# A two-layer transformer kernel on one core: the causal mask added by four 64x64 quarters of TensorE's array, and new places of the steps

## The chip, the core and the metric

The kernel runs on one core of one Trainium2 chip. A core has TensorE (PE, matrix multiplication; its weight loads are listed apart as PEld), VectorE (DVE), ScalarE (ACT), GpSimd (POOL) and SyncE (SP), which here only issues DMAs. Each engine runs its own instructions in order and waits for the others by semaphores. The metric is the device time of one execution in microseconds (us).

## What is computed

Two layers over 16 sequences of 256 tokens, 128 channels each. The first layer is causal attention (16 heads of 64, 4 key/value heads, rotary embedding) and a feed-forward part whose hidden layer is squared ReLU followed by a spike count. The second is an RWKV-like recurrence, a gated feed-forward part and a product with a Fourier matrix. The part that the change touches is the mask ahead of the softmax:

```
q = (hidden_states @ Wq).reshape(b, s, H, D).transpose(0, 2, 1, 3)
k = (hidden_states @ Wk).reshape(b, s, HKV, D).transpose(0, 2, 1, 3)
q = _apply_rope(q, cos, sin)
k = _apply_rope(k, cos, sin)
scores = jnp.einsum('bkgqd,bkpd->bkgqp', qg, k) * scale
causal = jnp.tril(jnp.ones((s, s), dtype=bool))
scores = jnp.where(causal, scores, jnp.float32(-1e+30))
probs = jax.nn.softmax(scores, axis=-1)
out = jnp.einsum('bkgqp,bkpd->bkgqd', probs, v).reshape(b, H, s, D)
```

## The kernel before

The 4096 tokens are cut into 8 chunks of 512 (two sequences). Attention of a chunk is cut into 24 units of 512 score columns, always taken in pairs: unit u (lane 0) and u+1 (lane 1) are two heads whose 64 channels lie in the lower and the upper 64 partitions. A unit of the first 128 queries holds 4 heads by 128 keys, one of the second 128 queries holds 2 heads by 256 keys. So a chunk has 12 pairs: 4 with 512 columns under the mask in each lane, and 8 with 256.

A pair goes through these steps. `score` (PE, L612) multiplies both lanes at once, each on half of the array's rows, into the banks s_bank0 and s_bank1. Then, still in `score`, two bf16 matmuls (L617), one for each lane, add the mask: the identity as weights, the mask as moving data, the whole array. `top` (DVE, L953) takes the row maximum, `exps` (ACT, L793) the exponentials and their sums, `rden` (DVE) the reciprocals, `norm` (POOL, L1171) scales, `turn` (PE, L629) transposes, `copy` (ACT, L809) empties the bank, `weigh` (PE, L647) multiplies by V, each lane on half of the array's columns, both into the one o_bank, and `leave` (ACT) empties that. The scores of the next pair wait until `exps` has read both units of this one, since there are two score banks.

Between them stand the steps of the rest: `xnT`, `rope0` to `rope4`, `V`, `fc`, `y` of the coming sequences, `att` (L594), and for the chunks before `x1t`, `zT`, `zhT`, `k`, `v`, `r`, `wkv0` to `wkv7`, `x2`, `x2t`, `gT`, `kk`, `gr`, `kv`, `my`, `fin`. In which order each engine has them is fixed by tables of numbers: every step has a place, in units, and an engine's steps are sorted by place. LAGS, EACH_SEQUENCE and EACH_CHUNK hold the places of the repeated part, HEAD those of the first chunk that differ, TAIL those of the end, where the last chunk is cut in halves (`@0`, `@1`). The program is a start, chunks 0 and 1, a loop over chunks 2 to 6, the last chunk and a tail.

`warm0` to `warm7` are matmuls of the identity into a score bank (L564) whose result nobody reads. WARM says how many. They stand at the end of the start (`warm6`, `warm7`) and in the tail.

Of the kernel before, what the change touches and what calls it, by code (L numbers as in the profile page):

```python
# [43 lines left out]
for b_ in range(NB):  # L44
    for t_ in range(2):
        for g_ in range(2):
# [30 lines left out]
    PE: {"xnT": 2.11, "rope0": 2.95, "rope1": 3.13, "rope2": 5.27, "V": 5.89, "rope3": 6.14, "fc0": 7.5,  # L77
          "rope4": 7.97, "fc1": 9.75, "y": 10.56},
    ACTS: {"lna": 0.89, "xnT": 1.54, "V": 5.25, "fc0": 6.95, "fc1": 8.57, "y": 11.13},
    DVE: {"ln": 0.16, "xnT": 2, "rope0": 3.61, "rope1": 4.59, "rope2": 5.95, "rope3": 6.97, "rope4": 8.17},  # L80
    POOL: {"ln": 0.14, "rope0": 3.96, "rope1": 4.59, "rope2": 7.16, "rope3": 7.17, "fc0": 7.17, "rope4": 8.22,
          "fc1": 9.75},
# [2 lines left out]
EACH_CHUNK = {
    PE: {"att0/0": 24.32, "att1/0": 24.91, "att0/1": 30.07, "att1/1": 30.28, "x1t": 32.57, "zhT": 37.92,
          "zT": 40.16, "k": 42.2, "v": 45.31, "r": 45.93, "my": 46.26, "x2": 52.15, "x2t": 53.26, "gT": 57.78,
          "kk0": 59.82, "kk1": 60.37, "kk2": 61.93, "gr": 61.99, "kk3": 63.07, "kv0": 64.37, "kv1": 64.85},
    ACTS: {"x1t": 31.99, "x1n": 35.59, "zhT": 37.5, "zT": 39.96, "v": 44.97, "wkv2": 45.97, "r": 47.27,
          "x2": 51.35, "x2t": 51.59, "x2n": 54.26, "gT": 58, "kk0": 58.71, "kk1": 59.95, "kk2": 61.85, "gr": 61.85,  # L90
          "kk3": 62.36},
    DVE: {"lif0": 12.89, "lif1": 17.31, "xadd": 17.94, "x1/0": 25.57, "x1/1": 31.58, "x1s": 32.9, "mix": 38.9,
          "wkv0": 43.91, "wkv1": 45.19, "my": 47.58, "wkv3": 47.64, "wkv4": 48.2, "wkv6": 49.63, "wkv5": 50.16,
          "wkv7": 51.21, "x2s": 53.17, "gmix": 58.96, "kv1": 65.18, "fin": 69.55},
    POOL: {"x1s": 34.7, "diff": 37.02, "wkv2": 46.05, "wkv4": 48.92, "fx": 53.73, "x2s": 55.02, "gT": 58,
          "kk0": 59.11, "kk1": 60.37, "kk2": 61.8, "kk3": 63},
    SP: {"cm": 0, "fin": 69.22},
}
HEAD = {
    PE: {"xnT/0": -10.95, "rope0/0": -6.58, "rope1/0": -6.02, "V/0": -4.84, "rope2/0": -4.77, "rope3/0": -4.73,  # L100
          "rope4/0": -3.45, "warm6": -0.54, "warm7": -0.31, "fc0/0": 0.37, "fc1/0": 1.83, "y/0": 6.22,
          "dft0": 7.57, "dft1": 8.12, "dft2": 13.29},
    ACTS: {"lna/0": -9.47, "xnT/0": -8.88, "V/0": -7.61, "fc0/0": 0.51, "fc1/0": 0.92, "y/0": 5.96, "dft0": 6.53,
          "dft1": 9.24, "dft2": 13.63},
    DVE: {"ln/0": -18.39, "cut0": -13.85, "cut1": -9.98, "xnT/0": -9.72, "rope0/0": -8.1, "rope1/0": -7.39,
          "rope2/0": -4.83, "rope3/0": -4.71, "rope4/0": -2.96, "cut2": -2.47, "cut3": -1.21},
    POOL: {"ln/0": -13.28, "rope0/0": -9.16, "rope1/0": -6.37, "rope2/0": -5.18, "rope3/0": -2.8, "rope4/0": -2.46,
          "fc0/0": 1.44, "fc1/0": 2.1},
    SP: {"load0": -11.35, "load1": 2.73, "load3": 4.29, "load4": 13.47, "load2": 18},
}  # L110
# [1167 lines left out]
```

## Time and profile before

| | us |
|---|---|
| median of 3 runs | 731.57 (730.88 to 732.97) |
| the profiled execution | 733.5 |
| its span, from the first to the last instruction | 731.7 |
| TensorE busy in the span | 677.4 (93%) |
| ScalarE / VectorE / GpSimd busy | 504.9 / 497.3 / 484.6 |
| mean granted TensorE clock | 0.981 of 2.4 GHz |

The views give busy time, starts and durations of groups of instructions, and the idle time ahead of them with the engine that ended it. A matmul's end is modelled and overlaps the next one's start, so what a matmul costs is read from start to start. One fp32 matmul leaves two records, one bf16 matmul one.

### The profile page before, as it was taken

What the parts mean: (1) busy time and instruction counts of PE and PEld (TensorE: products, weight loads), DVE (VectorE), ACT (ScalarE), POOL (GpSimd) and SP (SyncE); (2) the same over time, 40 slices, a digit from 0 to 9 for tenths busy, and PEclk for the clock granted to TensorE, in tenths of its full rate; (3) what the DMA queues carried; (4) which work ended last, traced back from release to release, by engine and by line L of the source; (5) the groups of instructions that cost most, each with busy time, mean ns of one, the idle gap of its engine ahead of it and who ended that gap; (6) DMA issues with size and microseconds to landing.
All of it is one profiled execution on the core that took longest, in us unless ns stands there. A gap on an engine that the chain in (4) does not pass through costs nothing. (4 is left out here: it accounts for less than half of the span.)

```text
span 731.7 us, 15238 instructions
## 1 busy us (share of the span) xinstructions
PE 677.4 (93%) x4416; PEld 472.1 (65%) x4416; DVE 497.3 (68%) x1211; ACT 504.9 (69%) x1619; POOL 484.6 (66%) x476
## 2 busy tenths in 40 slices
PE   5699999899999999999999999999999999997865
PEld 5576677567756667567756667567756776455454
DVE  6355755588658785778658785688658775585662
ACT  1358776878697767967697767967796768874413
POOL 3266846586877678766877678766777678455444
PEclk9789999899999999999999999999999999999998
DMA  4322303020201211030201211030201211000000
GB/s 129 98 76 56 99 26 81 1 73 23 58 24 34 76 29 50 0 87 21 57 22 39 69 29 50 4 96 8 57 22 43 65 31 44 2 15 1 0 15 15
DMA packets 35464, 31.51 MB, mean 43 GB/s; under 512 B 6112, under 2 KB 32480, under 8 KB 35424
## 3 DMA queue, kind: packets, MB, share of 16 engines
q1 hardware_dynamic: 35424, 31.03, 15.7%
q8 instruction: 19, 0.31, 0.2%
q14 instruction: 21, 0.17, 0.1%
HBM read 7.94 MB, written 2.10 MB: 14 GB/s over the span
## 5 line engine op out<-in xcount | busy, mean ns | idle before, releaser
L1171 POOL TENSOR_TENSOR probs<-probs,rden 128x512 f32<-128x512 f32 x192 | 205.6, 1080 | 110.0 <-DVE rden L1010 109.6
L793 ACT ACTIVATE probs<-s_bank,negmax 128x256 f32<-128x256 f32 (+1 forms) x512 | 207.7, 426 | 49.6 <-DVE negmax L953 49.6
L953 DVE TENSOR_REDUCE negmax<-s_bank 128x2 f32<-128x512 f32 (+1 forms) x192 | 123.4, 684 | 110.5 <-PE s_bank L617 110.5
L809 ACT ACTIVATE probsT<-t_bank 128x512 f32<-128x512 f32 x192 | 113.5, 617 | 40.1 <-PE t_bank L629 40.1
L612 PE MATMUL s_bank<-k_rot,q_rot 64*128 64x256 f32 (+1 forms) x1024 | 112.3, 350 | 10.2 <-ACT probs L793 6.3
L629 PE MATMUL t_bank<-ident,probs 128*128 128x128 f32 x768 | 114.4, 276 | 4.9 <-POOL probs L1171 4.8
L612 PEld LDWEIGHTS s_bank<-k_rot,q_rot 64*128 64x128 f32 x1024 | 77.6, 192 | 62.4 <-issue 44.1
L1178 POOL TENSOR_TENSOR direct<-direct,crossed 128x512 f32<-128x512 f32 x80 | 101.9, 1283 | 21.0 <-DVE crossed L1028 20.7
L629 PEld LDWEIGHTS t_bank<-ident,probs 128*128 128x128 f32 x768 | 90.4, 141 | 34.9 <-issue 16.7
L793 ACT ACTIVATION_READ_ACCUMULATOR probs<-s_bank,negmax 128x1 f32 x512 | 108.6, 212 | 0.0
L647 PE MATMUL o_bank<-probsT,v_sb 128*64 128x256 f32 (+1 forms) x640 | 104.6, 440 | 0.0
L1027 DVE TENSOR_TENSOR direct<-w_bank,rot 128x512 f32<-128x512 f32 x80 | 54.2, 678 | 22.8 <-PE w_bank L574 21.9
L1156 POOL TENSOR_TENSOR small<-small,m_half 128x2 f32<-128x2 f32 (+2 forms) x34 | 39.9, 1173 | 43.8 <-DVE small L940 43.1
L594 PE MATMUL w_bank<-o_T,wo 128*128 128x256 f32 x256 | 59.1, 380 | 0.1
L647 PEld LDWEIGHTS o_bank<-probsT,v_sb 128*64 128x64 f32 x640 | 37.7, 137 | 29.7 <-issue 14.7
L818 ACT ACTIVATE o_T<-o_bank 128x512 f32<-128x512 f32 x64 | 39.0, 610 | 22.9 <-PE o_bank L647 22.8
L1028 DVE TENSOR_TENSOR crossed<-w_bank,rot 128x512 f32<-128x512 f32 x80 | 54.3, 679 | 0.0
L594 PEld LDWEIGHTS w_bank<-o_T,wo 128*128 128x128 f32 x256 | 47.5, 190 | 6.7 <-issue 0.3
L1218 POOL TENSOR_TENSOR hid<-hid 128x512 f32<-128x512 f32 (+1 forms) x36 | 36.6, 1021 | 16.9 <-ACT hid L898 16.9
L617 PE MATMUL s_bank<-maskb,identb 128*128 128x256 bf16 (+1 forms) x192 | 45.4, 318 | 0.0
L572 PE MATMUL w_bank<-xnT,wq_upper 128*128 128x256 f32 x128 | 42.6, 333 | 0.0
L1010 DVE RECIPROCAL rden<-den 128x2 f32<-128x2 f32 (+1 forms) x192 | 28.1, 159 | 20.5 <-ACT probs L793 19.2
(157 smaller groups left out, 1256.1 us busy)
## 6 DMA issues: line engine op xcount, KB each, us to landing
q_rot<-direct SPq DMA_DIRECT2D x256, 64.0 KB, 2.0
k_rot<-direct SPq DMA_DIRECT2D x64, 64.0 KB, 2.0
x_tok<-in_x_rows SPq DMA_DIRECT2D x16, 128.0 KB, 2.5
x_cm<-in_x_cols SPq DMA_DIRECT2D x8, 256.0 KB, 3.1
out_cols<-fin SPq DMA_DIRECT2D x7, 256.0 KB, 2.1
o_T<-in_wq SPq DMA_DIRECT2D x1, 512.0 KB, 3.8
wo<-in_wo SPq DMA_DIRECT2D x1, 512.0 KB, 3.9
rot<-in_rot SPq DMA_DIRECT2D x1, 384.0 KB, 4.7
```

What stands on the lines that cost most here:

```text
L594: ins = mm(w[:, cols], lhsT[:, f, :], rhs[:, f, cols], start=(f == 0), stop=(f == n - 1))
L612: mm(s_bank[(u + lane) % S_BUFS][:, i * nk:(i + 1) * nk], q, k_rot[rows, G, b * S:b * S + nk], start=(i == 0), stop=False, skip_group_chec ...
L617: mm(diag, identb[:], maskb[:].unsqueeze(1).broadcast_to([P, n, P]), start=False, stop=True, skip_group_check=True).then_inc(s_done, 1)
L629: ins = tr(t_bank[u % T_BUFS][:, dst * P:(dst + 1) * P], probs[:, u % P_BUFS, src * P:(src + 1) * P], W["ident"][:])
L647: ins = mm(o_bank[lane * D:lane * D + D, at * P:at * P + n], v_sb[:, b * 2 + kt, head:head + D], probsT[:, (u - 1 + lane) % PT_BUFS, kt * ...
L793: ins = act_fn(p[:, i, :], s[:, i, :], ACT.Exp, bias=negmax[:, u % S_BUFS, i:i + 1], accum_out=den[:, u % P_BUFS, i:i + 1])
L809: act_fn(probsT[:, u % PT_BUFS, :], t_bank[u % T_BUFS][:], ACT.Copy).then_inc(pt_done, 1)
L953: nc.vector.tensor_reduce(negmax[:, u % S_BUFS, 0:n], heads(s_bank[u % S_BUFS], n), AX_X, ALU.max, negate=True).then_inc(negmax_done, 1)
L1027: tt(direct[i % NR][:], w, W["rot"][:, 0, :].unsqueeze(1).broadcast_to([P, 2, S]), ALU.mult).then_inc(rope_prod, 1)
L1028: tt(crossed[i % 2][:, ::-1, :], w, W["rot"][:, 1:3, :], ALU.mult).then_inc(rope_prod, 1)
L1171: tt(p, p, rden[:, u % P_BUFS, 0:n].unsqueeze(2).broadcast_to([P, n, 512 // n]), ALU.mult).then_inc(normed_p, 1)
L1178: tt(direct[i % NR][:], direct[i % NR][:], crossed[i % 2][:], ALU.add).then_inc(rope_done, 2)
```

## The change

The mask gets a second copy, turned by 64 rows, and `score` adds it by four matmuls in place of two. Each contracts 64 rows and writes 64 partitions, so each uses one quarter of the array: lane 0 the two quarters on the diagonal, lane 1 the two others. The semaphore s_done becomes one for each lane, with two increments for each pair; `top` and POOL's `rope0` wait accordingly. All tables of places have new numbers, and WARM has other counts. Nothing else is changed.

```diff
-WARM = {"warm0": 24, "warm1": 2, "warm2": 13, "warm3": 15, "warm4": 2, "warm5": 1, "warm6": 11, "warm7": 15}
+WARM = {"warm0": 10, "warm1": 1, "warm2": 8, "warm3": 7, "warm4": 8, "warm5": 1, "warm6": 3, "warm7": 1}
...
+LOWER, UPPER = slice(0, P // 2), slice(P // 2, P)
...
-        identb, maskb = sb("identb", [P, P], BF16), sb("maskb", [P, P], BF16)
+        identb, maskb = sb("identb", [P, P], BF16), sb("maskb", [P, 2, P], BF16)
...
                 for lane in range(2):
                     diag = heads(s_bank[(u + lane) % S_BUFS], n)[:, :, nk - P:nk]
-                    mm(diag, identb[:], maskb[:].unsqueeze(1).broadcast_to([P, n, P]), start=False, stop=True,
-                       skip_group_check=True).then_inc(s_done, 1)
+                    for rows, other in ((LOWER, UPPER), (UPPER, LOWER)):
+                        mm(diag[other if lane else rows], identb[rows, rows],
+                           maskb[rows, lane, :].unsqueeze(1).broadcast_to([P // 2, n, P]), start=False, stop=True,
+                           skip_group_check=True).then_inc(s_done[lane], 1)
...
-                dve.wait_ge(s_done, it.count(chunk, NU, u + 1))
+                dve.wait_ge(s_done[u % 2], it.count(chunk, NU, u - u % 2 + 2))
...
-    PE: {"weigh": (-2.92, 5.005, 4.93, 3.51), "score": (0.01, 0.01, 0.01, 0.01), "turn": (3.08, 2.33, 2.99, 2.91)},
+    PE: {"weigh": (-3.31, 5.005, 5.005, 3.37), "score": (0.01, 0.01, 0.01, 0.01), "turn": (3.29, 2.54, 2.99, 2.72)},
...
+    mask = np.where(k > q, NEG, 0.0)
+    return {"rot": rot, "ident": np.eye(P), "mask": np.stack([mask, np.roll(mask, P // 2, axis=0)], axis=1), "dft": dft}
```

How the places move instructions is shown at three places. The line numbers of the changed kernel are a few higher (L612 becomes L613, L617 L620, L629 L633, L647 L651).

First TensorE in the loop, from the scores of pair 12 to those of pair 14. Before:

```order
L612 MATMUL s_bank<-k_rot,q_rot 128x128 x8
L617 MATMUL s_bank<-maskb,identb 128x512 x2
L568 MATMUL w_bank<-gmixed,f_wk 128x512
L629 MATMUL t_bank<-ident,probs 128x128 x8
L557 MATMUL w_bank<-ident,zh_tok 128x128 x4
L647 MATMUL o_bank<-probsT,v_sb 64x256 x4
L568 MATMUL w_bank<-gmixed,f_wk 128x512
L568 MATMUL w_bank<-gmixed,f_wr 128x512
L612 MATMUL s_bank<-k_rot,q_rot 128x128 x8
L617 MATMUL s_bank<-maskb,identb 128x512 x2
```

The same place of the changed kernel:

```order
L613 MATMUL s_bank<-k_rot,q_rot 128x128 x8
L620 MATMUL s_bank<-maskb,identb 64x512 x4
L569 MATMUL w_bank<-gmixed,f_wk 128x512
L558 MATMUL w_bank<-ident,zh_tok 128x128 x4
L633 MATMUL t_bank<-ident,probs 128x128 x4
L569 MATMUL w_bank<-gmixed,f_wk 128x512
L633 MATMUL t_bank<-ident,probs 128x128 x4
L569 MATMUL w_bank<-gmixed,f_wr 128x512
L651 MATMUL o_bank<-probsT,v_sb 64x256 x4
L613 MATMUL s_bank<-k_rot,q_rot 128x128 x8
L620 MATMUL s_bank<-maskb,identb 64x512 x4
```

The weighing (o_bank) has moved from the middle of the full-array matmuls to directly ahead of the next scores; another weighing, ahead of pair 22, has moved in the same way.

Second TensorE in the tail, around the transposes of the last half's x2 (x_sb). Before:

```order
L729 MATMUL w_bank<-xn1T,short 128x256
L731 MATMUL w_bank<-rwkv,a_wo 128x256
L564 MATMUL s_bank<-ident 128x128 x15
L557 MATMUL w_bank<-ident,x_sb 128x128 x2
L557 MATMUL w_bank<-ident,g_tok 128x128 x2
L564 MATMUL s_bank<-ident 128x128 x2
```

The same place of the changed kernel:

```order
L565 MATMUL s_bank<-ident 128x128 x7
L733 MATMUL w_bank<-xn1T,short 128x256
L735 MATMUL w_bank<-rwkv,a_wo 128x256
L558 MATMUL w_bank<-ident,x_sb 128x128 x2
L558 MATMUL w_bank<-ident,g_tok 128x128 x2
L565 MATMUL s_bank<-ident 128x128 x8
```

`warm3` was between `x2@1` and `x2t@1` with 15 matmuls; it is now ahead of `x2@1` with 7, and `warm4` has 8 in place of 2.

Third VectorE in the tail, from `wkv3@0` (b_pad) to the reciprocals of the first half. Before:

```order
L1087 SCALAR_TENSOR_TENSOR b_pad<-exps 128x256
L1090 SCALAR_TENSOR_TENSOR a_pad<-exps,gap_s 128x256
L1121 SCALAR_TENSOR_TENSOR gate<-gate,w_bank 128x512
L1051 SCALAR_TENSOR_TENSOR mixed<-diff,vecs,h_pad 128x256 x3
L1061 SCALAR_TENSOR_TENSOR p_pad<-decay,w_bank 128x256
L1078 TENSOR_SCALAR exps<-gap_y 128x256 x2
L1078 TENSOR_SCALAR exps<-gap_s 128x256 x2
L1130 SCALAR_TENSOR_TENSOR fin<-gate,fin 128x512
L1095 TENSOR_TENSOR quot<-exps,b_pad 128x256
L1097 TENSOR_TENSOR quot<-quot,exps 128x256
L1101 RECIPROCAL quot<-quot 128x128 x2
```

The same place of the changed kernel:

```order
L1055 SCALAR_TENSOR_TENSOR mixed<-diff,vecs,h_pad 128x256 x3
L1091 SCALAR_TENSOR_TENSOR b_pad<-exps 128x256
L1094 SCALAR_TENSOR_TENSOR a_pad<-exps,gap_s 128x256
L1125 SCALAR_TENSOR_TENSOR gate<-gate,w_bank 128x512
L1065 SCALAR_TENSOR_TENSOR p_pad<-decay,w_bank 128x256
L1134 SCALAR_TENSOR_TENSOR fin<-gate,fin 128x512
L1099 TENSOR_TENSOR quot<-exps,b_pad 128x256
L1101 TENSOR_TENSOR quot<-quot,exps 128x256
L1105 RECIPROCAL quot<-quot 128x128
L1082 TENSOR_SCALAR exps<-gap_y 128x256 x2
L1082 TENSOR_SCALAR exps<-gap_s 128x256 x2
L1105 RECIPROCAL quot<-quot 128x128
```

`mix@1` (mixed) has moved ahead of `wkv3@0`, and `wkv1@1` (exps, the arguments of the last half's exponentials) behind `fin`, `wkv4@0` (quot) and one of the two reciprocals.

## Rows read from the trace of the kernel before

**Rows 1.** The page's first part: busy us (share of the span) xinstructions.

```profile
PE 677.4 (93%) x4416; PEld 472.1 (65%) x4416; DVE 497.3 (68%) x1211; ACT 504.9 (69%) x1619; POOL 484.6 (66%) x476
```

**Rows 2.** Stretches, one loop pass: busy us of each engine, granted clock, DMA share, GB/s.

```profile
327.30:409.20 81.90, 80.23 (x529) 54.67 (x528) 60.53 (x145) 62.49 (x201) 60.27 (x58) 1.00 0.15 42
```

**Rows 3.** Waits in that pass: us in total, times, longest.

```profile
PE s_bank L612 <- ACT probs L793: 0.3, 1, 0.3
...
PEld s_bank L612 <- ACT probs L793: 2.6, 4, 0.9
```

**Rows 4.** The page's costliest groups, the mask matmuls: count, busy us, mean ns.

```profile
L617 PE MATMUL s_bank<-maskb,identb 128*128 128x256 bf16 (+1 forms) x192 | 45.4, 318 | 0.0
```

**Rows 5.** TensorE in order of time in that pass: start us, us, instruction, count.

```profile
327.26 1.14 PE L612 MATMUL s_bank<-k_rot,q_rot 64*128 64x256 f32 x8
328.32 0.39 PE L617 MATMUL s_bank<-maskb,identb 128*128 128x256 bf16 x2
328.55 1.02 PE L568 MATMUL w_bank<-xn1T,m_fft 128*128 128x512 f32 x2
329.51 1.08 PE L647 MATMUL o_bank<-probsT,v_sb 128*64 128x256 f32 x8
330.52 2.00 PE L594 MATMUL w_bank<-hid,wproj 128*128 128x256 f32 x8
332.35 1.04 PE L629 MATMUL t_bank<-ident,probs 128*128 128x128 f32 x8
...
368.22 0.39 PE L617 MATMUL s_bank<-maskb,identb 128*128 128x256 bf16 x2
368.55 1.08 PE L647 MATMUL o_bank<-probsT,v_sb 128*64 128x256 f32 x8
...
374.31 0.61 PE L617 MATMUL s_bank<-maskb,identb 128*128 128x512 bf16 x2
374.75 1.02 PE L568 MATMUL w_bank<-gmixed,f_wk 128*128 128x512 f32 x2
```

**Rows 6.** TensorE in order of time at the start of the program.

```profile
15.64 5.97 PE L564 MATMUL s_bank<-ident 128*128 128x128 f32 x52
22.66 1.16 PE L612 MATMUL s_bank<-k_rot,q_rot 64*128 64x128 f32 x16 [1.05 <-DMA q_rot<-direct]
...
28.25 2.08 PE L612 MATMUL s_bank<-k_rot,q_rot 64*128 64x128 f32 x16 [2.47 <-DMA q_rot<-direct]
```

**Rows 7.** The stretch from 20 to 40 us, columns as in rows 2.

```profile
20.00:40.00 20.00, 13.11 (x87) 10.65 (x85) 7.57 (x24) 8.51 (x38) 7.44 (x9) 0.69 0.30 82
```

**Rows 8.** The chain that ended last, in order of time: start us, us, what.

```profile
707.31 1.22 PE w_bank L731 x2
708.53 4.29 PE s_bank L564 x30
712.81 0.23 PE w_bank L557 x2
...
718.18 3.91 PE w_bank L568 x12
...
729.08 0.42 DVE fin L1130
```

**Rows 9.** ScalarE in the tail, the copy between them.

```profile
708.56 0.38 ACT L886 ACTIVATE x_sb<-w_bank 128x256 f32<-128x256 f32 x1 [5.49 <-PE w_bank L731]
```

**Rows 10.** VectorE in order of time in the tail.

```profile
689.71 0.69 DVE L1087 TENSOR_TENSOR_SCAN b_pad<-exps 128x256 f32<-128x256 f32 x1 [1.98 <-issue]
...
691.48 1.27 DVE L1051 SCALAR_TENSOR_TENSOR mixed<-diff,vecs,h_pad 128x256 f32<-128x256 f32 x3
...
695.26 0.68 DVE L1130 SCALAR_TENSOR_TENSOR fin<-gate,fin 128x512 f32<-128x512 f32 x1
...
696.78 1.76 DVE L1101 RECIPROCAL quot<-quot 128x128 f32<-128x128 f32 x2
```

**Rows 11.** The last stretch, columns as in rows 2.

```profile
715.00:731.70 16.70, 10.63 (x40) 7.82 (x40) 4.03 (x11) 5.05 (x13) 6.81 (x11) 0.87 0.05 16
```

More of the change, by code:

```diff
@@ L69 @@
 LAGS = {
-    PE: {"weigh": (-2.92, 5.005, 4.93, 3.51), "score": (0.01, 0.01, 0.01, 0.01), "turn": (3.08, 2.33, 2.99, 2.91)},
-    ACTS: {"exps": (-0.05, -0.56, 0.14, -0.63), "copy": (3.02, 2.02, 2.59, 2.53), "leave": (14.28, 4.2, 10.83, 3.65)},
-    DVE: {"top": (-0, -1, 0.64, -0.33), "rden": (1.31, 1.15, 1.79, 0.83)},
-    POOL: {"norm": (0.43, 0.85, 1.53, 1.04)},
+    PE: {"weigh": (-3.31, 5.005, 5.005, 3.37), "score": (0.01, 0.01, 0.01, 0.01), "turn": (3.29, 2.54, 2.99, 2.72)},
+    ACTS: {"exps": (-0.11, -0.8, 0.1, -0.82), "copy": (2.47, 1.68, 2.27, 2.41), "leave": (12.28, 4.51, 8.54, 3.28)},
+    DVE: {"top": (-0.11, -1.06, 0.44, -0.55), "rden": (0.86, 0.82, 1.6, 0.84)},
+    POOL: {"norm": (0.55, 1.01, 1.34, 0.85)},
     SP: {},
@@ L76 @@
 EACH_SEQUENCE = {
[L77 to L82, printed above, removed]
@@ L83 @@
-    SP: {"ln": 0.13, "rope0": 4.28, "rope1": 4.52, "rope2": 5.44, "rope3": 6.79, "rope4": 7.98},
+    PE: {"xnT": 2.33, "rope0": 3.1, "rope1": 3.17, "rope2": 5.03, "V": 5.33, "rope3": 6.57, "fc0": 7.64,
+          "rope4": 7.8, "fc1": 9.6, "y": 11.2},
+    ACTS: {"lna": 1.19, "xnT": 1.62, "V": 5.63, "fc0": 6.47, "fc1": 8.88, "y": 10.65},
+    DVE: {"ln": 0.14, "xnT": 2.18, "rope0": 3.64, "rope1": 4.08, "rope2": 5.93, "rope3": 6.8, "rope4": 8.38},
+    POOL: {"ln": 0.2, "rope0": 3.6, "rope1": 5.72, "rope2": 5.92, "fc0": 7.38, "rope3": 8.22, "rope4": 8.27,
+          "fc1": 9.4},
@@ L84 @@
+    SP: {"ln": 0.07, "rope0": 1.77, "rope1": 4.54, "rope2": 5.33, "rope3": 7.71, "rope4": 8.26},
 }
 EACH_CHUNK = {
[L86 to L97, printed above, removed]
+    PE: {"att0/0": 24.85, "att1/0": 24.98, "att0/1": 30.47, "att1/1": 31.35, "x1t": 32.26, "zhT": 36.54,
+          "zT": 40.15, "k": 42.81, "v": 45.75, "r": 45.81, "my": 46.17, "x2": 51.65, "x2t": 52.84, "gT": 57.48,
+          "kk0": 59.36, "kk1": 60.43, "kk2": 61.27, "gr": 61.95, "kk3": 62.7, "kv0": 64.75, "kv1": 65.06},
@@ new lines @@
+    ACTS: {"x1t": 31.65, "x1n": 35.43, "zhT": 36.28, "zT": 40.05, "v": 45.36, "wkv2": 45.67, "r": 46.7,
+          "x2": 51.48, "x2t": 51.9, "x2n": 52.95, "gT": 58.09, "kk0": 59.26, "kk1": 59.72, "kk2": 61.46,
+          "gr": 61.47, "kk3": 62.24},
+    DVE: {"lif0": 12.31, "lif1": 16.8, "xadd": 17.71, "x1/0": 24.22, "x1/1": 32.04, "x1s": 33.01, "mix": 38.82,
+          "wkv0": 44.32, "wkv1": 45.38, "my": 47.34, "wkv3": 47.57, "wkv4": 48.16, "wkv6": 48.54, "wkv5": 50.2,
+          "wkv7": 50.31, "x2s": 53.27, "gmix": 59.4, "kv1": 65.06, "fin": 69.95},
@@ L98 @@
+    POOL: {"x1s": 34.02, "diff": 36.93, "wkv2": 47.29, "wkv4": 48.2, "x2s": 52.39, "fx": 54.28, "gT": 57.61,
+          "kk0": 58.95, "kk1": 60.87, "kk2": 61.2, "kk3": 62.51},
+    SP: {"cm": 0, "fin": 71.59},
 }
 HEAD = {
[L100 to L109, printed above, removed]
+    PE: {"xnT/0": -9.72, "rope0/0": -9.1, "rope1/0": -5, "rope2/0": -4.04, "rope3/0": -3.05, "V/0": -3.04,
+          "rope4/0": -2.98, "warm7": -2.34, "warm6": -1.96, "fc0/0": 0.97, "fc1/0": 1.59, "y/0": 4.01,
+          "dft0": 7.11, "dft1": 9.87, "dft2": 10.21},
@@ new lines @@
+    ACTS: {"lna/0": -13.34, "xnT/0": -7.75, "V/0": -4.64, "fc0/0": 0.94, "fc1/0": 1.48, "y/0": 3.2, "dft0": 6.98,
+          "dft1": 9.04, "dft2": 11.22},
+    DVE: {"ln/0": -18.5, "cut0": -13.45, "xnT/0": -12, "cut1": -10.24, "rope0/0": -6.16, "rope1/0": -3.77,
+          "rope2/0": -3.29, "rope3/0": -2.97, "cut2": -2.91, "rope4/0": -0.13, "cut3": -0.04},
+    POOL: {"ln/0": -18.47, "rope0/0": -13.28, "rope1/0": -10.69, "rope2/0": -6.74, "rope3/0": -4.24,
+          "rope4/0": 0.04, "fc0/0": 1.63, "fc1/0": 2.43},
@@ L138 @@
-    SP: {"fin": 19.49, "fin@0": 44.87, "fin@1": 51.79},
+    PE: {"x1t@0": 4.27, "x2": 4.48, "x2t": 5.54, "gT": 9.01, "x1t@1": 9.42, "warm0": 9.75, "zhT@0": 15.16,
[7 rows of a table added]
+    ACTS: {"x1t@0": 3.59, "x2": 4.66, "x2t": 4.86, "x1n@0": 5.53, "x2n": 6, "gT": 8.45, "zhT@0": 8.52,
[6 rows of a table added]
+    DVE: {"wkv6": 0.71, "wkv5": 0.93, "wkv7": 2.52, "x1s@0": 4.07, "x2s": 4.43, "gmix": 9.08, "x1s@1": 11.5,
[5 rows of a table added]
+    POOL: {"fx": 1.98, "x1s@0": 5.71, "x2s": 7.02, "gT": 8.36, "x1s@1": 12.62, "diff@0": 14.49, "kk0": 16.05,
[4 rows of a table added]
+    SP: {"fin": 19.3, "fin@0": 46.26, "fin@1": 48.62},
@@ L333 @@
 EARLY = [("ident", [P, P]), ("wk", [P, 1, 2, P]), ("wq", [P, PAIRS // 2, 2, P]), ("rot", [P, 3, S]), ("wv", [P, HKV * D]),
-         ("mask", [P, P]), ("wfc", [P, F]), ("wproj", [P, NF, P])]
+         ("mask", [P, 2, P]), ("wfc", [P, F]), ("wproj", [P, NF, P])]
 LATE = [("vecs", [P, 12]), ("wo", [P, PAIRS, P]), ("dft", [P, 5, P]), ("w_re", [P, P]), ("w_im", [P, P]),
@@ L1175, in program @@
                         if name == "rope0":
-                            wait(pool, s_done, it.count(chunk, NU, (b + 1) * HALF, -1))
+                            for lane in range(2):
+                                wait(pool, s_done[lane], it.count(chunk, NU, (b + 1) * HALF, -1))
                         tt(direct[i % NR][:], direct[i % NR][:], crossed[i % 2][:], ALU.add).then_inc(rope_done, 2)
```

8 lines of the change are left out of this document (2 added, 6 removed), and 44 rows, old and new, of the table TAIL.

## The prediction, made blind

> **What bounds the kernel now.** I read the page's first part, then the stretches of one loop pass, then the waits in it, and last TensorE in order of time. The page says that TensorE is busy for 677.4 of 731.7 us and the others for some 500 [rows 1]. The reader is to see that this isn't an average over unlike stages: a loop pass takes 81.90 us, and TensorE is busy for 80.23 of them at full clock, ScalarE for 62.49 at most of the rest [rows 2]. The waits then show what little is left: the longest kind at the matrix itself is 0.3 us in a pass, and the weight loads of the scores wait 4 times for exponentials, 2.6 us in all [rows 3]. So in the loop, five of the eight chunks, TensorE's own work sets the time, and in 4 of 12 pairs it comes close to a second limit, the exponentials of the pair before. At both ends it is otherwise. At the start, the first two groups of scores wait for DMAs of rotated queries [rows 6]. In the tail, the end is set by a chain of small steps over all engines, with TensorE's matmuls as links of it [rows 8].
>
> A busy TensorE isn't one at its peak, so costs are taken from start to start. A mask pair of 256 columns followed by a full-array matmul costs 328.55 - 328.32 = 0.23 us, one of 512 columns 374.75 - 374.31 = 0.44; followed by a matmul on half of the columns it costs 368.55 - 368.22 = 0.33 [rows 5]. So to go from one shape of the array to another costs 0.10 us, and to stay in one costs nothing.
>
> **The change part by part.** *The mask in quarters.* Two halves of the array do run at once in this trace. Eight records of 256 columns take 1.83 us on the full array (330.52 to 332.35), 1.01 us where pairs use halves of the columns (329.51 to 330.52), and 1.06 us where pairs use halves of the rows (327.26 to 328.32) [rows 5]. The columns' halves even write one bank, o_bank. Four quarters at once is not in the trace. Its bounds are these. If all four run together, a pair of lanes costs one stream in place of two, and 0.115 or 0.22 us is saved. If only two run together, it costs two streams as now, and nothing is saved. If none do, it costs four. I take all four together, since the halves of both kinds do, and the four quarters overlap neither in the array nor in the partitions of a bank.
>
> A chunk has 8 pairs with 256 columns and 4 with 512 (192 mask matmuls, two for each of 96 pairs [rows 4]). Saved: 8 x 0.115 + 4 x 0.22 = 1.80 us.
>
> Against it stands the shape. Before, the mask had the full array's shape, and so had what followed it in 11 of 12 pairs; the one change of shape was ahead of the mask. Now there is one ahead of it and one behind it: 11 x 0.10 = 1.10 us more. The trace has no change out of a quarter; 0.10 is what each kind here costs, and 0 and 0.20 are the bounds I keep for it.
>
> *TensorE's order in the loop.* Two weighings in each chunk now stand directly ahead of scores, in place of between full-array matmuls. Each spares one change of shape: 0.20 us less. Sum for a chunk: -1.80 + 1.10 - 0.20 = -0.90 us, for eight chunks -7.2.
>
> *What of that is kept.* A shorter mask doesn't end the exponentials sooner: lane 0's mask ends when it did, and lane 1's exponentials follow lane 0's on ScalarE. Where the next scores wait for them, TensorE only waits longer. That is 4 of 12 pairs [rows 3], so I count two thirds: -4.8 us. The other moves of the loop, on ScalarE, VectorE, GpSimd and SyncE, change the neighbours of steps that have slack (none of these engines is busy over 63 of 82 us); I take 0 for them, with what the waits of rows 3 could give or cost, half a us a chunk, as bounds: 4 us either way. The second semaphore of `top` and of `rope0` costs nothing while TensorE is the one waited for; the mask's larger load and its cast lie in the wait for the DMAs of rows 6.
>
> *The start.* 26 identity matmuls (52 records, 5.97 us) become 4. They lie in the wait for the queries: they end at 21.6, and the scores start at 22.66 when the DMA lands [rows 6]. So taking them away saves nothing by itself. But the first scores took 1.16 us for what took 2.08 after a wait, when the stretch was at half clock for part (0.69 in the mean) [rows 6, 7]. With TensorE idle from about 16.4 to 22.6 us, the first scores would come at half clock: 0.92 us, and the first matmuls behind them as much again. The next scores wait 2.47 us for a DMA anyway, and this hides most. I take +0.5, with 0 and +2.5 as bounds.
>
> *The tail.* Of the chain, 4.29 us are `warm3`, 30 records between the last half's x2 and its transpose [rows 8]. The order now has it ahead of x2, where TensorE waits for VectorE. What it hid then comes out: the copy x_sb, done at 708.56 + 0.38 = 708.94, or 0.41 after x2 [rows 9]. So -4.29 + 0.41 = -3.9. Against it, `wkv1@1` now runs behind `fin`, `wkv4@0` and one reciprocal: from 695.26 to 696.78, and half of 1.76, together 2.4 us later; `mix@1` has left its place ahead of that (691.48, 1.27) for a wait of 1.98 us [rows 10]. Net +1.1 for the exponentials of the last half, which GpSimd and VectorE wait for in the chain. At the very end both gates now come ahead of both `fin`, and one of 0.42 us [rows 8] stands ahead of the last: +0.4. A `kk` moved ahead of `gr` gives as much back: -0.4.
>
> Then the clock. 57 identity matmuls in the tail become 35, and even before, the last 16.70 us had a mean of 0.87, so 4.3 us of them were at the half of 2.4 GHz [rows 11]. The chain has long matmul links there, such as 3.91 us [rows 8]. I take one more us, with 0 and +4 as bounds. The tail: -3.9 + 1.1 + 0.4 - 0.4 + 1.0 = -1.8.
>
> **The sum.** -4.8 + 0.5 - 1.8 = -6.1 us. The profiled execution took 733.5 (span 731.7), so 727.4 by it; it lies 1.9 over the median of the runs, 731.57, and by the median the changed kernel takes 725.5.
>
> **The rivals.** *Two quarters at a time.* The streams take as long as before, and what is left in the loop is the changes of shape, 8 x (1.10 - 0.20) = +7.2 us on an engine that sets the time; with the start and the tail +5.9: 737.5, slower. For it speaks that no row shows four; against it, that both kinds of halves do run together. It decides from the point where a pair of 256 columns costs, up to the matmul behind it, more than now and its twelfth of the 0.20 us spared elsewhere: 0.23 + 0.02 = 0.25 us.
>
> *The two halves of a lane in turn.* Lane 0's two quarters are on different rows and write the same bank. If such two can't run at once, the order (lane 0 lower, upper, lane 1 lower, upper) leaves three streams, since only the middle two overlap: +1.80 where the forecast has -1.80, so +2.7 us a chunk, 21.6 in all, less 1.3 for the ends: 752. Rows 5 show different columns in one bank at once, but not different rows; rows on halves have a bank each. The Trainium skill ("TensorEngine Tiling (Array Packing)", Restrictions and Gotchas) says that different row tiles cannot access the same PSUM bank simultaneously, which is this rival. Its page "PSUM — Partial Sum Buffer" says in its terms that different quadrants of one bank may be accessed at the same time, which is the forecast. By the first the sum would be 752, by the second 725.5.
>
> *The gain goes into waits.* More than a third of the pairs could meet the exponentials once TensorE is ahead, and the tail's clock could fall further (+3). Then the loop gives about 1.5 and the ends give nothing: 730, no change that can be told. For it speak the four waits of rows 3, against it that they are short.
>
> *The new places give more.* If the waits of rows 3 shrink as well, by 1 us a pass, and the tail's clock holds: 717.
>
> **How the numbers follow.** Forecast, 719 to 729.3: 0.56. Waits eat it, within 0.3% of 731.57 (some 2.2 us, about what a measurement of this kernel can tell from no change): 0.15. Two at a time: 0.12. Halves in turn: 0.08. More than forecast: 0.09. Faster 0.56 + 0.09 = 0.65, same 0.15, slower 0.20. The range has to hold all but 0.2: it leaves out the 0.08 at 752 and part of the 0.09, and reaches from 718 to 738.
>
> **What would show it.** Mask pairs in the changed trace: from the first quarter to the matmul behind them 0.21 us for 256 columns and 0.32 for 512, with the shape's 0.10 in it; near 0.33 and 0.54, two run at a time; near 0.45 and 0.75, halves in turn. A loop pass of about 81.3 us, with waits of the scores' weight loads for exponentials above 2.6 us. The first scores at over 1.16 us. In the tail, no identity matmuls on the chain between x2 and its transpose, and the exponentials of the last half about a us later against the first half's. I am wrong if the pass isn't shorter, or if the ends move by more than the passes do.

## The result, and the profile after

The changed kernel takes 715.83 us at the median of 4 runs (713.44 to 716.46), the kernel before 732.27 beside it: ratio 0.977, 95% interval 0.974 to 0.980, or 16.4 us less. The forecast was 725.5 with a range from 718 to 738. The execution profiled after is the fastest of its four (713.44 us, span 711.6), so the traces differ by 20.1 us of span and the medians by 16.4.

Between the first scores of each chunk and of the next, the 20.1 us divide thus (my sums over the starts of scores in both traces): the start up to the first scores 0.2, the first two chunks 146.9 to 140.1, the five loop passes 81.87 to 80.38 each, the last chunk 70.75 to 69.0, and from the last scores to the end 82.0 to 78.1. In the first two chunks, the trace of before has a stretch of 6.8 us at half clock (137 to 144 us) that the one after has not. It cost some 1.3 us: chunk 1 takes 75.3 us there and 74.0 in kernel 3 below, which has the same places in that chunk and no such stretch.

The page's first part (busy us, share of the span, instructions), which answers to [rows 1]:

```profile
PE 655.0 (92%) x4520; PEld 453.3 (64%) x4520; DVE 495.5 (70%) x1211; ACT 505.2 (71%) x1619; POOL 480.1 (67%) x476
```

One loop pass, the stretch from 20 to 40 us and the last 16.7 us, with the columns of [rows 2]; they answer to [rows 2, 7, 11]:

```profile
318.80:399.20 80.40, 78.94 (x551) 53.92 (x551) 60.34 (x146) 62.49 (x201) 59.59 (x58) 1.00 0.16 43
20.00:40.00 20.00, 12.97 (x95) 10.55 (x95) 9.48 (x26) 9.06 (x39) 8.26 (x10) 0.74 0.23 61
694.90:711.60 16.70, 10.26 (x46) 7.45 (x44) 4.24 (x11) 4.83 (x13) 6.93 (x12) 1.00 0.05 16
```

The pass is 1.5 us shorter where 0.6 was forecast, and the last stretch is at full clock, where it was 0.87. The waits of that pass, which answer to [rows 3]:

```profile
PE s_bank L613 <- ACT probs L797: 0.6, 1, 0.6
PE w_bank L558 <- ACT x_tok L786: 0.4, 1, 0.4
...
PEld s_bank L613 <- ACT probs L797: 2.3, 3, 1.1
```

The mask's groups by form, which answer to [rows 4]:

```profile
L620 PE MATMUL s_bank<-maskb,identb 64*64 64x256 bf16 x256 | 19.4, 293 | 0.0
L620 PE MATMUL s_bank<-maskb,identb 64*64 64x512 bf16 x128 | 13.4, 407 | 0.0
```

TensorE in order of time at the start and in a pass, which answers to [rows 5, 6]:

```profile
15.60 1.05 PE L565 MATMUL s_bank<-ident 128*128 128x128 f32 x8
22.50 2.08 PE L613 MATMUL s_bank<-k_rot,q_rot 64*128 64x128 f32 x16 [5.85 <-DMA q_rot<-direct]
...
30.48 1.18 PE L613 MATMUL s_bank<-k_rot,q_rot 64*128 64x128 f32 x16
...
324.50 0.41 PE L620 MATMUL s_bank<-maskb,identb 64*64 64x512 bf16 x4
324.83 2.42 PE L595 MATMUL w_bank<-o_T,wo 128*128 128x256 f32 x10
...
338.88 0.30 PE L620 MATMUL s_bank<-maskb,identb 64*64 64x256 bf16 x4
339.11 0.66 PE L558 MATMUL w_bank<-ident,x_sb 128*128 128x128 f32 x4
339.52 0.36 PE L573 MATMUL w_bank<-xnT,wq_upper 128*128 128x256 f32 x1
...
357.95 0.30 PE L620 MATMUL s_bank<-maskb,identb 64*64 64x256 bf16 x4
358.18 1.08 PE L651 MATMUL o_bank<-probsT,v_sb 128*64 128x256 f32 x8
```

Four quarters of 293 ns each end 0.30 us after the first began (338.88): all four run at once, their starts 3 to 4 ns apart. A matmul's end is modelled, but the starts say the same: the next matmul follows 0.23 us behind the first quarter (338.88, 339.11), where the forecast had 0.33 for two at a time and 0.45 for halves in turn. So the rivals at 737.5 and 752 fell. The Trainium skill ("TensorEngine Tiling (Array Packing)", Restrictions and Gotchas) says that different row tiles cannot access the same PSUM bank simultaneously; the trace doesn't bear that out for these quarters, which write different partitions. The Trainium skill ("PSUM — Partial Sum Buffer", Terms) says of two engines that different quadrants of one bank may be accessed at the same time; the trace shows the same of two tiles of TensorE. From the mask to the next matmul a pair of 512 columns now takes 0.34 us where it took 0.44, but one of 256 takes 0.23, as before [rows 5].

The end of the tail, in the chain that ended last, which answers to [rows 8]:

```profile
690.89 0.43 DVE rwkv L1113
691.37 0.71 PE w_bank L735 x2
692.13 0.26 issue
692.39 0.66 ACT g_tok L786 x2
...
706.13 2.01 PE w_bank L595 x8
...
708.50 0.42 DVE fin L1134
```

No identity matmul stands between the last half's x2 (691.37) and its transposes any more.

### The profile page after: what moved, and what is told of

It reads as the page before. It is cut to its first block and busy times, and to the rows that moved or that the text cites. A ratio compares the mean times of both kernels' runs of the same rounds, so it can differ in the third digit from the quotient of the medians.

```text
span 711.6 us, 15465 instructions
## 1 busy us (share of the span) xinstructions
PE 655.0 (92%) x4520; PEld 453.3 (64%) x4520; DVE 495.5 (70%) x1211; ACT 505.2 (71%) x1619; POOL 480.1 (67%) x476
## 5 line engine op out<-in xcount | busy, mean ns | idle before, releaser
L813 ACT ACTIVATE probsT<-t_bank 128x512 f32<-128x512 f32 x192 | 115.2, 625 | 18.2 <-PE t_bank L633 18.2
L613 PE MATMUL s_bank<-k_rot,q_rot 64*128 64x256 f32 (+1 forms) x1024 | 110.7, 346 | 14.0 <-ACT probs L797 7.9
L613 PEld LDWEIGHTS s_bank<-k_rot,q_rot 64*128 64x128 f32 x1024 | 76.4, 189 | 64.4 <-issue 50.2
L633 PE MATMUL t_bank<-ident,probs 128*128 128x128 f32 x768 | 112.2, 275 | 2.0 <-POOL probs L1175 2.0
L797 ACT ACTIVATION_READ_ACCUMULATOR probs<-s_bank,negmax 128x1 f32 x512 | 113.4, 222 | 0.0
L633 PEld LDWEIGHTS t_bank<-ident,probs 128*128 128x128 f32 x768 | 88.5, 141 | 25.6 <-issue 19.7
L651 PE MATMUL o_bank<-probsT,v_sb 128*64 128x256 f32 (+1 forms) x640 | 103.7, 437 | 0.4
L651 PEld LDWEIGHTS o_bank<-probsT,v_sb 128*64 128x64 f32 x640 | 37.5, 135 | 37.2 <-issue 22.2
L1223 POOL TENSOR_TENSOR hid<-hid 128x512 f32<-128x512 f32 (+1 forms) x36 | 34.7, 970 | 19.2 <-ACT hid L902 18.6
L569 PE MATMUL w_bank<-gmixed,f_wk 128*128 128x512 f32 (+1 forms) x72 | 34.8, 574 | 2.4 <-DVE gmixed L1121 1.4
```

The source lines that it names most:

```text
L613: mm(s_bank[(u + lane) % S_BUFS][:, i * nk:(i + 1) * nk], q, k_rot[rows, G, b * S:b * S + nk], start=(i == 0), stop=False, skip_group_chec ...
L633: ins = tr(t_bank[u % T_BUFS][:, dst * P:(dst + 1) * P], probs[:, u % P_BUFS, src * P:(src + 1) * P], W["ident"][:])
L651: ins = mm(o_bank[lane * D:lane * D + D, at * P:at * P + n], v_sb[:, b * 2 + kt, head:head + D], probsT[:, (u - 1 + lane) % PT_BUFS, kt * ...
L797: ins = act_fn(p[:, i, :], s[:, i, :], ACT.Exp, bias=negmax[:, u % S_BUFS, i:i + 1], accum_out=den[:, u % P_BUFS, i:i + 1])
L813: act_fn(probsT[:, u % PT_BUFS, :], t_bank[u % T_BUFS][:], ACT.Copy).then_inc(pt_done, 1)
```

## The experiments

All ratios are to the kernel before in the same runs (732.3 to 732.9 us). The pass is that of the loop in each trace, and the changes of shape are those that I counted in it.

| kernel | us, median | ratio (95%) | pass | changes of shape |
|---|---|---|---|---|
| before | 732.3 to 732.9 | 1 | 81.87 | 42 |
| changed | 715.8 | 0.977 (0.974 to 0.980) | 80.38 | 51 |
| 1, quarters alone | 735.9 | 1.004 (1.003 to 1.006) | 82.34 | 53 |
| 2, places alone | 710.1 | 0.971 (0.968 to 0.973) | 79.80 | 40 |
| 3, start alone | 732.1 | 0.999 (0.998 to 1.000) | 81.88 | 42 |
| 4, tail alone | 728.3 | 0.994 (0.993 to 0.996) | 81.88 | 42 |
| 5, quarters at two pairs | 709.9 | 0.970 (0.968 to 0.971) | 79.81 | 41 |
| 6, four weighings moved | 725.6 | 0.991 (0.989 to 0.992) | 82.0 | 36 |
| 7, TensorE's places, tail | 723.5 | 0.987 (0.985 to 0.989) | 81.30 | 40 |
| 8, the others' places, tail | 724.7 | 0.991 (0.987 to 0.994) | 81.84 | 42 |
| 9, one weighing moved | 710.2 | 0.970 (0.968 to 0.971) | 79.63 | 39 |

My first theory, A, was that the quarters are the small part of the gain, some 3 us, and the places the large one. Its rival, B, was that the places pay only with the quarters.

**1. The quarters alone.** The tables and `WARM` of the kernel before, all else as changed:

```diff
-    PE: {"weigh": (-3.31, 5.005, 5.005, 3.37), ...
+    PE: {"weigh": (-2.92, 5.005, 4.93, 3.51), ...
...
-WARM = {"warm0": 10, "warm1": 1, "warm2": 8, ...
+WARM = {"warm0": 24, "warm1": 2, "warm2": 13, ...
```

> The kernel before with the mask in four quarters and nothing else: all its old places and all its identity matmuls stay. Theory A (the quarters are the small part): only the 4 pairs of a chunk with 512 columns gain, 0.10 us each (0.340 against 0.443 us from the mask to the next matmul), the 8 with 256 columns gain nothing (0.234 against 0.23), so 8 x 0.4 = 3.3 us at most, 728 to 730 beside a kernel before of 731.6 to 732.3. Theory B (the quarters are the large part, since they let TensorE reach the scores sooner): 8 us or more less, 724 or below. The forecast as it stood had -4.8 for this edit: 727.

Measured: 735.88 us, slower than before by 3.0 us in the medians. Both theories fall: the quarters are no small gain but a loss. (The forecast's -4.8 holds two weighings as well, which this kernel doesn't move; without them it has 8 x 0.70 x 2/3 = 3.7 us less, 728.)

**2. The places alone.** The changed kernel with its mask in two matmuls on the full array again:

```diff
-                    for rows, other in ((LOWER, UPPER), (UPPER, LOWER)):
-                        mm(diag[other if lane else rows], identb[rows, rows],
-                           maskb[rows, lane, :].unsqueeze(1).broadcast_to([P // 2, n, P]), start=False, stop=True,
-                           skip_group_check=True).then_inc(s_done[lane], 1)
+                    mm(diag, identb[:], maskb[:, 0, :].unsqueeze(1).broadcast_to([P, n, P]), start=False, stop=True,
+                       skip_group_check=True).then_inc(s_done[lane], 2)
```

> The changed kernel with all its new places and counts of identity matmuls, but the mask added by two full-array matmuls as before. Theory A (the places are the large part): 718 to 720, 3.3 us over the changed kernel's 715.8 at most, and a loop pass of 80.8 us. Theory B (the places pay only with the quarters): 725 or more, a pass near 81.9 us as before.

Measured: 710.07 us, faster than the changed kernel, and a pass of 79.80. Neither theory had that. So the places bring 2.07 us a pass, and the quarters take 0.58 of them back; alone they cost 0.47.

Where, the order of time shows. The same place of kernel 2 as the second pair above:

```profile
336.88 0.39 PE L619 MATMUL s_bank<-maskb,identb 128*128 128x256 bf16 x2
337.11 0.60 PE L558 MATMUL w_bank<-ident,x_sb 128*128 128x128 f32 x4
337.46 0.36 PE L573 MATMUL w_bank<-xnT,wq_upper 128*128 128x256 f32 x1
```

From the mask to the transposes it is 0.23 us in both kernels. But the four transposes take 0.35 us here (337.11 to 337.46) and 0.41 behind the quarters (339.11 to 339.52), and their group is 0.60 here and 0.66 there. The loss lies one matmul further than I had measured. The same holds in the order of before. Its trace:

```profile
272.63 0.39 PE L617 MATMUL s_bank<-maskb,identb 128*128 128x256 bf16 x2
272.86 1.89 PE L594 MATMUL w_bank<-o_T,wo 128*128 128x256 f32 x8
274.40 0.47 PE L572 MATMUL w_bank<-xnT,wq_upper 128*128 128x256 f32 x1
...
292.44 0.61 PE L617 MATMUL s_bank<-maskb,identb 128*128 128x512 bf16 x2
292.88 1.02 PE L568 MATMUL w_bank<-gmixed,f_wk 128*128 128x512 f32 x2
```

And that of kernel 1:

```profile
272.92 0.30 PE L620 MATMUL s_bank<-maskb,identb 64*64 64x256 bf16 x4
273.16 1.99 PE L595 MATMUL w_bank<-o_T,wo 128*128 128x256 f32 x8
274.80 0.47 PE L573 MATMUL w_bank<-xnT,wq_upper 128*128 128x256 f32 x1
...
292.83 0.41 PE L620 MATMUL s_bank<-maskb,identb 64*64 64x512 bf16 x4
293.17 1.12 PE L569 MATMUL w_bank<-gmixed,f_wk 128*128 128x512 f32 x2
```

In what follows a matmul is a record with a weight load of its own, and an f32 matmul leaves two of them. The eight records behind the first mask take 1.54 and 1.64 us; the two behind the second stand for 1.02 and 1.12, so the pair of 512 columns gives back the 0.10 that it had won. The record of the first matmul behind a change of shape is longer than that of the next, by the part of its weight load that nothing hides: 57 ns for a transpose, 105 for the other f32 matmuls (697 in place of 592 ns for 512 columns). That the load is what shows, its own records tell. Those behind the first mask, in the kernel before and in kernel 1:

```profile
272.76 1.60 PEld L594 LDWEIGHTS w_bank<-o_T,wo 128*128 128x128 f32 x8
...
273.15 1.59 PEld L595 LDWEIGHTS w_bank<-o_T,wo 128*128 128x128 f32 x8
```

Before, the first of these loads starts 0.10 us ahead of its matmul, while the mask streams (272.76, 272.86). Behind the quarters it starts only with its matmul (273.15, 273.16), and so it is at every change of shape in a pass of the changed kernel: the load starts 1 to 3 ns ahead of its matmul. The mask's own first matmul was that first one before, and its bf16 identity costs it only 11 ns there (390 against 379). So the two full-array mask matmuls stood where a change of shape is cheap, and the quarters move it onto weights where it is dear. The Trainium skill ("TensorEngine Tiling (Array Packing)", Key Properties) says that changing the tiling mode drains TensorE; the trace agrees, in that no load starts early behind a change. The Trainium skill ("TensorE: Matmul & The Clock Gate", LDWEIGHTS) gives a load as its columns over 1.2, in ns, for 128 of them 107; the trace's load records last some 97 ns for the bf16 identity, 140 for a transpose and 190 for other f32 weights, so it comes near that only for the first.

This is theory C: a change of shape is paid twice, 0.10 to 0.13 us up to the first matmul behind it, and 0.01 to 0.10 between that and the next. Over both intervals (the shortest of four passes for each of the 12 pairs) kernel 1 loses 0.46 of its 0.47 us, and the changed kernel 0.45 of its 0.58; the last 0.13 are waits. With the starts of one pass of the changed kernel set beside those of kernel 2, they stand at two places: 0.09 us more ahead of a product with wk, which waits for VectorE's xnT_rest, and 0.08 behind the first record of a product with gmixed, whose weight load waits for VectorE.

**3. The start alone.** Before with the new `HEAD`, and 3 and 1 for `warm6` and `warm7` in place of 11 and 15.

> The kernel before with the new places of the start and 4 identity matmuls there in place of 26, nothing else. Theory A (fewer of them let the half clock come and go while TensorE waits for the queries anyway, and it is back some 10 us sooner): the first chunk's fifth scores come about 3 us earlier (39.92 us before, 36.99 in the changed kernel) and the whole stays 3 us shorter: 728.5. Rival (the half-clock stretch falls a little later anyway, or the first chunk waits for ScalarE and GpSimd, so that nothing is kept): 731 to 732.5. The forecast had +0.5 for this: 732.

Measured: 732.11 us, 0.8 less (0.1 to 1.5). TensorE in order of time:

```profile
15.53 1.05 PE L564 MATMUL s_bank<-ident 128*128 128x128 f32 x8
22.44 2.08 PE L612 MATMUL s_bank<-k_rot,q_rot 64*128 64x128 f32 x16 [5.86 <-DMA q_rot<-direct]
28.87 1.16 PE L612 MATMUL s_bank<-k_rot,q_rot 64*128 64x128 f32 x16 [1.37 <-ACT probs L793]
39.22 1.67 PE L612 MATMUL s_bank<-k_rot,q_rot 64*128 64x256 f32 x8
```

The first scores do come at half clock (2.08 us where they took 1.16), the second 0.62 us later than in [rows 6], and the third already 0.7 earlier than before. Theory A's 3 us fall: chunk 0 is 71.4 us long, as against 71.6. What made it 67.9 in the changed kernel (67.7 in kernel 2) must be the loop's places, which chunk 0 uses too, alone or with those of the start; no run has them all without the start's.

**4. The tail alone.** Before with the new `TAIL` and `warm0` to `warm5`.

> The kernel before with the new places of the tail and its fewer identity matmuls, nothing else. Theory A (the tail brought some 4 us by itself): 727 to 728. Rival (it brought only what the forecast gave it, -1.8, and the rest of the shorter end came from the loop's places): 729.5 to 730. A clock that falls for want of identity matmuls would show as a half-clock stretch where the trace of before has none, and as 731 or more.

Measured: 728.26 us, 4.6 less, and 4.0 from the last scores to the end (82.0 to 78.0). Theory A held here. The half clock in the tail did grow, to one stretch of 10.2 us (694.5 to 704.8) where before has two of 3.4, but the 731 that was to come with it did not.

**5. Quarters where they pay.** Kernel 2 with quarters at scores 2 and 10 of each chunk:

```diff
+                    if u not in (2, 10):
+                        mm(diag, identb[:], maskb[:, 0, :]...).then_inc(s_done[lane], 2)
+                        continue
                     for rows, other in ((LOWER, UPPER), (UPPER, LOWER)):
```

> All new places, with quarters at only two of a chunk's twelve pairs (scores 2 and 10, the latter directly ahead of a weighing) and two full-array matmuls at the other ten. Theory C (a change of shape is paid twice, at the first matmul behind it and again between that one and the next, 0.06 us where the weights behind load in 140 ns and 0.10 where they load in 190): counted over both intervals, the pair ahead of a weighing gains 0.09 us, that of scores 2 gains 0.04, and the other ten lose 0.45 + 0.13 = 0.58 together. So a pass is 79.67 us, 0.13 under that of the places alone, and the whole 1.0 less: 709.0. Rival (the quarters cost something of their own, such as their 4 weight loads or two semaphores, for each pair): two of twelve cost a sixth of the changed kernel's 5.8: 711.

Measured: 709.89 us, a pass of 79.81. Neither number came. In the trace both pairs gain what C says (0.09 up to the weighing behind scores 10, 0.04 behind scores 2), but waits take all of it again: 0.09 for VectorE's xnT_rest behind scores 2, and 0.07 at the product with gmixed behind scores 10. C holds for the pairs, and its sum for the pass doesn't.

**6. Four weighings ahead of scores.** Kernel 2 with:

```diff
-    PE: {"weigh": (-3.31, 5.005, 5.005, 3.37), ...
-    ACTS: {..., "leave": (12.28, 4.51, 8.54, 3.28)},
+    PE: {"weigh": (-3.31, 5.005, 5.005, 5.005), ...
+    ACTS: {..., "leave": (12.28, 4.51, 8.54, 4.7)},
```

> All new places with the full-array mask, and the four weighings of a chunk that stand between full-array matmuls put directly ahead of scores too (with the copies out of their bank later on ScalarE). That is 4 fewer changes of shape in a pass (40 to 36), and no other instruction. Theory C: each spares the change behind the weighing, 0.10 + 0.06 to 0.10 us, 0.7 in a pass of 79.80, 5.5 in all: 704.5. The price of 0.10 that the forecast used gives 0.4 a pass: 707. Rival (the weighings' later copies hold up ScalarE's exponentials, so that scores wait): 710 or more, with the wait of the scores' weight loads for exponentials above 2.6 us in a pass.

Measured: 725.63 us and a pass of 82.0, 2.2 more than kernel 2. This is the rival's side (710 or more), but not its mechanism. The waits of a pass:

```profile
PE w_bank L573 <- DVE xnT_rest L1021: 1.3, 1, 1.3
PE w_bank L569 <- DVE gmixed L1119: 0.7, 1, 0.7
PE w_bank L569 <- ACT hid L900: 0.5, 1, 0.5
...
PEld s_bank L613 <- ACT probs L795: 1.8, 3, 0.8
```

The scores' wait for exponentials did not grow (1.8 us). But three of the weighings had stood where an input of TensorE's next step was being made (xnT_rest, gmixed) or its bank emptied (into hid), and filled that time; without them TensorE waits there, 2.5 us in three places, where kernel 2 has 0.3. The kernel has fewer changes of shape and is slower. The copies on ScalarE moved with the weighings, and no run tells the two moves apart.

**7 and 8. TensorE's places of the loop, and the others'.** Both with the tail of kernel 4:

```diff
 # 7: LAGS, EACH_SEQUENCE and EACH_CHUNK of the changed kernel for PE alone
 # 8: the same for ACTS, DVE, POOL and SP alone
```

> The kernel before with the full-array mask, the tail's new places and identity matmuls (alone 728.3), and of the loop's new places those on TensorE alone. Theory D (most of the loop's 2.07 us a pass is TensorE's own order: 2 fewer changes of shape, 0.35 to 0.4, and turns put where they don't wait): -1.3 a pass, a pass of 80.6, 718 in all. Rival (the waits went because ScalarE, VectorE and GpSimd come to the turns' inputs sooner): less than -0.7 a pass, 722 or more.

> The same with the loop's new places on ScalarE, VectorE, GpSimd and SyncE alone, TensorE's order in the loop as before. Theory D: -0.5 a pass or less, 724 or more. Rival (the other engines' places shorten the waits): a pass of 80.6 or less, 718 or less. If neither this nor TensorE's order alone brings much and both together bring 2.07, they only fit each other: both at 726 or more.

Measured: 723.46 us with a pass of 81.30, and 724.69 with 81.84. Of the 2.07 us, TensorE's order brings 0.57 alone and the other engines' 0.03; together they bring over three times that sum. The rival to kernel 7 had its size right (less than 0.7 a pass, 722 or more), theory D that of kernel 8 (724 or more). Kernel 8 as a whole is 3.6 us under kernel 4, whose tail it has, though its pass is not shorter: the first two chunks take 142.3 us there and 145.2 in kernel 4, the last 69.8 and 70.8. Each half alone has waits of its own. Waits of kernel 7 in a pass (L559 is here `gr`, whose bank ScalarE has still to empty into hid, and L585 is `kv`):

```profile
PE w_bank L559 <- ACT hid L889: 1.2, 1, 1.2
...
PE w_bank L585 <- POOL hid L1209: 0.4, 1, 0.4
```

Of kernel 8 (L563 begins a product with xnT, L620 are the turns):

```profile
PE w_bank L563 <- DVE xnT_rest L1010: 1.0, 2, 0.7
PE t_bank L620 <- POOL probs L1162: 0.6, 2, 0.3
...
PEld t_bank L620 <- POOL probs L1162: 1.7, 2, 1.1
```

And of kernel 2, which has both:

```profile
PE s_bank L613 <- ACT probs L795: 0.6, 1, 0.6
PE w_bank L573 <- DVE xnT_rest L1021: 0.3, 1, 0.3
PE w_bank L558 <- ACT x_tok L784: 0.2, 1, 0.2
```

In its new order TensorE no longer waits in its turns (kernel 7 has no such wait, kernel 8 still has), but it reaches `gr` sooner, and only with the others' new places is the bank empty by then. Theory D, that most of it is TensorE's own order, fell by the size (0.57 in place of 1.3): what the order saves at the turns it mostly pays ahead of `gr` and `kv`.

**9. One weighing ahead of scores.** Kernel 2 with `weigh19` alone at lag 5.005.

> All new places with the full-array mask, and one of a chunk's weighings (the tenth of twelve, between the last mask of the chunk and a turn) put directly ahead of the next chunk's first scores. No step behind it gains or loses an input that it waits for, so this is the price of one change of shape from full-array weights to another shape and back, with no wait beside it. Theory C (paid twice: 0.10 at the first transpose behind the weighing and 0.057 between it and the second): the pass is 0.15 to 0.16 us shorter than the 79.80 of the places alone, 79.65; the whole about 1.2 less, 709 beside 710. The forecast's price of 0.10 alone: 79.70. Rival (what the weighing covered there shows up as a wait): 79.8 or more. The time of the whole can't tell these apart, the pass in the trace can.

Measured: a pass of 79.57 to 79.66, 79.63 in the mean of five, 0.17 less than kernel 2, and the stretch from the last scores of the chunk to the next scores 0.15 less. That is theory C's price (0.16) and not the 0.10 of the forecast. The whole is 710.2 us, as kernel 2's; here the first chunk (69.3 for 67.7 us) and the tail (79.3 for 78.1) were longer, each with more of it at half clock.

## Why the prediction was wrong

The time, 715.83 us, lies below the range, since two terms were wrong, one to each side, the larger by far more than its bound. That the sign came out right is luck as far as the loop goes: the forecast had the loop's gain from the quarters, which cost time, and nothing from the places, which brought it. Only the tail's gain came from where it was looked for.

**The mask's quarters.** Forecast: -0.70 us a chunk, -5.6 in all (with the weighings' -0.20 a chunk -7.2, of which -4.8 kept). Measured: +3.0 alone, +5.8 with the new places (715.83 against 710.07; from different runs, but their intervals of ratio lie apart). That the four quarters run together was right. The step that failed is "to go from one shape of the array to another costs 0.10 us, and to stay in one costs nothing". It was measured from the mask to the first matmul behind it. The change from quarters to the full array costs 0.127 there (0.234 less the stream of 0.107, 0.340 less 0.213), which eats all that a pair of 256 columns saves, and 0.057 or 0.105 again before the second. The second part lay in my own rows: I read 1.83 us for eight full-array matmuls behind a weighing [rows 5] as eight streams; 8 x 0.215 are 1.72, and the other 0.11 is that load. Over both intervals, a chunk's masks lost 0.45 to 0.46 us where the forecast had -1.80 + 1.10 = -0.70. The bound of 0.20 for a change would have held it, but I kept it for the first interval only and didn't carry 11 x 0.20 = 2.2, which exceeds the 1.80 saved, through to a loss.

**What is kept.** The "two thirds" were a share of a gain that wasn't there, so no run shows them.

**The other moves of the loop.** Forecast: 0, with 4 us either way, and -0.20 for two weighings. Measured: -2.07 a pass (kernel 2). Kernel 2 lies 22.8 us under before, of which start and tail alone make 0.8 and 4.6; some 17 are the loop's. Two steps failed. One is that the other engines' steps "have slack", so that their places cost nothing: an engine busy for 63 of 82 us can still be late where TensorE needs its one result. The other is a term that wasn't there: of TensorE's own moves the forecast priced the two weighings alone, and its turns and transposes moved too. Kernels 7 and 8 show that neither kind of move gives the 2.07 without the other (0.57 and 0.03). The two changes of shape are worth 0.3 to 0.4 (0.16 each by kernel 9, 0.2 by theory C where f32 projections stood behind), and the rest is waits. [Rows 3] showed me 2.9 us of waits for exponentials; those hardly moved (2.9 again in the changed kernel). And "the longest kind at the matrix itself is 0.3 us" was misread; the same view of the kernel before begins with a longer one:

```profile
PE w_bank L557 <- ACT x_sb L886: 0.4, 1, 0.4
PE t_bank L629 <- POOL probs L1171: 0.3, 1, 0.3
```

These two are among those that went, in kernels 2 and 7 alike. In the starts of TensorE's matmuls they were 0.6 us ahead of the transposes of x2, whose copy x_sb ScalarE makes, and 0.5 and 0.2 within and ahead of turns, whose probabilities come from GpSimd. I bounded the moves by the one kind of wait that I had rows for.

**The start.** Forecast +0.5, measured -0.8 (-1.5 to -0.1). The half clock in the first scores was right; that it would only cost was not. In kernel 3 it lasts as long as before, 13.7 us, but half of it comes sooner (19.9 to 26.7 us, the rest 33.5 to 40.3, where before has 27.7 to 41.4), and chunk 1 starts 0.4 us sooner. Where the rest of the 0.8 comes from isn't shown.

**The tail.** Forecast -1.8, measured -4.6, or -4.0 between the last scores and the end. The -3.9 for `warm3` was right: from the last half's x2 to its transposes it is 5.3 us before (707.31 to 712.65) and 1.2 after (691.37 to 692.55), and from rwkv to the end 24.4 and 20.3. The +1.1 came too: the last half's exponentials end 7.8 us after the first half's before, 9.1 after. But the first half's now come 1.2 us earlier, counted from the last scores, so it cost 0.1, which I hadn't foreseen. The +1.0 for the clock was wrong: the last 16.7 us are at full clock now, and the half clock, 6.8 us as before, stands at 682 to 690 us, where TensorE waits 3.1 us for rwkv of the first half and then fills time with 7 identity matmuls (14 records).

**The rivals.** "The new places give more" (717, at 0.09) is nearest in time, but not by its mechanism: the waits of rows 3, which it has shrink by 1 us a pass, stayed. The places gave far more than that by other waits, and the quarters took part of it back. The fastest kernel here is kernel 2, without them.

## What to carry to other kernels

Price a change of the array's shape up to the second record behind it, not the first, and by the weights that stand behind it: a small bf16 matmul just there is cheap, and taking it away can cost more than its stream. A new order pays through waits that fit each other over several engines, so neither half tells what both will give; bound such moves by the sum of all small waits of a pass, not by one kind (here five kinds at the matmuls, 1.6 us a pass, of which the forecast used 0.3 and the 2.6 at the scores' weight loads). And before a step is moved to spare something, see what it fills where it stands.

## What the runs showed of the hardware

Four 64x64 quarters, two of them of different rows in each bank, ran at once, with starts 3 to 4 ns apart. A matmul behind a change of shape had part of its weight load in the open: 11 of 97 ns for a 128-column bf16 identity, 57 of 140 for an f32 transpose, 105 of 190 for other f32 weights; in a stream of one shape none of it showed. In the changed kernel, with fewer identity matmuls at both ends, the mean granted clock was 0.979 to 0.988 in four runs, before 0.981 to 0.991 in seventeen; in its profiled execution the half clock of the tail fell mostly where TensorE waited or ran identity matmuls.
